# Pair-attention kernel: twenty fields appended by a transfer inside SBUF, and a second folded pair of steps in each round

## The chip, the cores and the metric

One core of one Trainium2 chip runs the kernel. The metric is the device time of one execution in microseconds (us). A profile is one profiled execution of the same program; all rows below come from it.

## What is computed

For each of 2048 batch rows, `x` has 40 fields of 64 values. Every pair of fields (780 pairs) is multiplied value by value, a small layer with ReLU gives each pair a logit, a softmax runs over the pairs, and the weighted sum of the products goes through one last vector.

```python
p = x[:, ROW, :]; q = x[:, COL, :]          # ROW, COL: the 780 pairs
inner = p * q
h = relu(einsum('bpe,he->bph', inner, W1) + b1)
logits = einsum('bph,oh->bpo', h, W2) + b2
attn = softmax(logits, axis=1)
pooled = sum(inner * attn, axis=1)
y = pooled @ Wl.T + bl
```

All tensors are float32.

## The kernel before, in words

**Tiling.** Two batch rows lie side by side in the 128 partitions (64 values each) and make a duo. A step is two duos, a chunk eight steps, a round 32 steps (four chunks). There are 512 steps, 64 chunks, 16 rounds. Below, a step is often named by its place in its round (0 to 31), and a chunk by its number n.

**Chunks.** SyncE (SP) loads the rows of a chunk with four DMAs (`load_rows`, line 284). VectorE turns them with one 32x32 block transpose (`turn`, line 637), which leaves 40 fields per duo in `xt`, at a stride of 60. Fields 0 to 19 must stand once more behind field 39, so that the shifted products can be taken without a wrap: VectorE copies them (`extend`, line 645). `scale_rows` (line 653) makes a scaled copy for the chunk's gram matrices. `TURN_AT = -6` puts the turn of chunk n behind the products of step 8n-6, `SPREAD_AT = -2` puts `extend` and `scale_rows` behind step 8n-2. There are three `xt` buffers.

**Products.** `products` (line 670) makes the products of four steps at a time from step 32 on: one instruction for each half of the pairs (line 664) and a small one between them (line 657). They go to a ring of 16 steps in `inner`. I call the four steps a group.

**TensorE.** For every step it runs the first layer of two halves (line 446, 16 matmuls each) and, one step or so behind, the score of an earlier step (line 473, 16 matmuls), which turns hidden values into logits. Behind each step 8n-3 it runs the gram matrices of chunk n (line 409). `scores_behind` lists which scores follow which step; where a step is named in `SCORE_GAPS`, none does.

**ScalarE.** It empties each half with a ReLU (line 543) out of one of three PSUM slots, which the gram matrices use in turn as well. It copies the gram matrices out (line 528), from where SP stores them to DRAM with twelve DMAs (`store_gram`, line 295). At the end of a round SP waits until the stores have landed and loads the round's gram matrices back (`load_gram`, lines 303 to 307).

**Folded pairs.** Two neighbouring steps t and t+1 can share one score: their first layers are laid out with sorted hidden units (line 427), VectorE adds the two hidden tiles with the fitting signs (`fold_hidden`, line 708), and one score serves both. From round 1 on, `FOLD_AT = [16]` makes one such pair in a round. VectorE's addition comes ahead of its products of step t+8 and waits for ScalarE's ReLU of step t+1; the shared score comes behind step t+5.

**Order.** Each engine runs its own list in order. SP's loop, once for each chunk n: wait until chunk n is turned, load the rows of chunk n+2, store the gram matrices of chunk n (which waits for ScalarE's copy of them), and behind the fourth chunk of a round load the round's gram matrices. VectorE runs, in order of steps: a folded addition, the products, the turn, `extend` and `scale_rows`, then the softmax work of the round before (step 7: a maximum that waits for ScalarE's copy of the logits; steps 13 and 14: two weighted sums).

Of the kernel before, what the change touches and what calls it, by code (L numbers as in the profile page):

```python
# [19 lines left out]
def pair_attention_kernel(nc, x, w1, b1, w2, b2, wl, bl, y):  # L20
# [9 lines left out]
    SPAN = FIELDS // 2  # L30
# [40 lines left out]
    with ExitStack() as ctx:  # L71
# [82 lines left out]
        slots_filled = sem("slots_filled")  # L154
        slots_emptied = sem("slots_emptied")
        xt_ready = sem("xt_ready")
        scaled_ready = sem("scaled_ready")
        gram_stored = [sem(f"gram_stored{s}") for s in range(2)]
        gram_loaded = sem("gram_loaded")
# [40 lines left out]
            return inner_counts[s, half]  # L200


        FOLD_AT = [16]
        FOLD_ROUND = 1
        FOLD_ADD_AT = 8
        FOLD_SCORE_AT = 5
        folded = [r * ROUND_STEPS + at for r in range(FOLD_ROUND, ROUNDS) for at in FOLD_AT]
        fold_of = {t + part: (t, part) for t in folded for part in range(2)}
        SCORE_GAPS = (13,)
        plain = [s for s in range(STEPS) if s not in fold_of]  # L210
        scores_between, scores_behind, scored = {}, {}, []
        for s in range(STEPS + 1):
# [15 lines left out]
            return sum(s < r * ROUND_STEPS for s in scored)  # L228


        TURN_AT = -6
        SPREAD_AT = -2
        GRAM_AT = -3

        gram_after = {n * CHUNK_STEPS + GRAM_AT: n for n in range(2, CHUNKS)}
        gram_after.update({3: 0, 7: 1})
        turn_after = {n * CHUNK_STEPS + TURN_AT: n for n in range(2, CHUNKS)}
        turn_after[4] = 1
        spread_after = {n * CHUNK_STEPS + SPREAD_AT: n for n in range(1, CHUNKS)}


# [36 lines left out]
        @block.sync  # L278
        def _(sp):
            def load_rows(n):  # L280
                for half in range(2):
                    for part in range(2):
                        to, of = rows_of(n, half, part, 0, BLOCKS)
                        sp.dma_start(to, of).then_inc(x_loaded[n % 2], 16)

            def store_gram(n):
                sp.wait_ge(slots_emptied, count_to("gram", n))
                r, k = n // CHUNKS_PER_ROUND, n % CHUNKS_PER_ROUND * CHUNK_STEPS
                for j in range(STEP_DUOS):
                    for half in range(2):  # L290
                        of = j * TILE + half * SPAN

                        for to, at, count in ((0, 0, FIELDS),) if half == 0 else ((0, SPAN, SPAN), (SPAN, 0, SPAN)):
                            for ab in range(2):
                                sp.dma_start(
                                    gram_dram[r, j, half, ab, k:k + CHUNK_STEPS, :, to:to + count].rearrange(
                                        "k i n -> i k n"),
                                    gram_rows[n % 2][of:of + SPAN, ab, :, at:at + count]).then_inc(
                                        gram_stored[n % 2], 16)

            def load_gram(r):
                for parity in range(2):
                    sp.wait_ge(gram_stored[parity], 16 * GRAM_STORES * CHUNKS_PER_ROUND // 2 * (r + 1))
                if r:
                    sp.wait_ge(sums_done, SUMS * r)
                for j in range(STEP_DUOS):
                    sp.dma_start(gram[:, j * SPAN * FIELDS:(j + 1) * SPAN * FIELDS],
                                 gram_dram[r, j].rearrange("h a k i n -> (h a k) (i n)")).then_inc(gram_loaded, 16)

            def load_first(half, first, last, loaded):  # L310
                for part in range(2):
                    to, of = rows_of(0, half, part, first, last)
                    sp.dma_start(to, of).then_inc(loaded, 16)

            load_first(0, 0, FIRST_BLOCKS, first_loaded)
            sp.dma_start(w1_rows[0:BLOCK, :].rearrange("r (t e) -> r t e", e=BLOCK), w1_blocks[0]).then_inc(w1_loaded, 16)
            sp.dma_start(b1_col[0:HIDDEN, :], b1.rearrange("(h o) -> h o", o=1)).then_inc(b1_loaded, 16)
            load_first(0, FIRST_BLOCKS, BLOCKS, x_loaded[0])
            sp.dma_start(wl_col[0:HIDDEN, :], wl.rearrange("o e -> e o")).then_inc(wl_loaded, 16)
            load_rows(1)  # L320
            sp.dma_start(w2_rows[:, :], w2.to_broadcast([P, HIDDEN])).then_inc(rows_loaded, 16)
            sp.dma_start(b1_rows[:, :], b1.rearrange("(o h) -> o h", o=1).to_broadcast([P, HIDDEN])).then_inc(
                rows_loaded, 16)
            for column, value in ((b2_col, b2), (bl_col, bl)):
                sp.dma_start(column[:, :], value.rearrange("(h o) -> h o", o=1).to_broadcast([P, 1])).then_inc(
                    offsets_loaded, 16)
            for n in range(CHUNKS):
                if n + 2 < CHUNKS:
                    sp.wait_ge(x_turned, n + 2)
                    load_rows(n + 2)  # L330
                store_gram(n)
                if n % CHUNKS_PER_ROUND == CHUNKS_PER_ROUND - 1:
                    load_gram(n // CHUNKS_PER_ROUND)

            sp.wait_ge(y_ready, 1)
            sp.dma_start(y_dram, y_out[:, :].rearrange("r (a k) -> r a k", a=2)).then_inc(y_stored, 16)
            sp.wait_ge(y_stored, 16)
# [287 lines left out]
        def _(dve):  # L625
            def turn(n, first, last):


                if last == FIRST_BLOCKS:
                    dve.wait_ge(first_loaded, 64)  # L630
                else:
                    dve.wait_ge(x_loaded[n % 2], 64 * (n // 2 + 1))
                if n >= XT_RING:
                    dve.wait_ge(slots_filled, count_to("gram", n - XT_RING))
                duos = slice(first * BLOCK // FIELDS, last * BLOCK // FIELDS)
                whole = xt[n % XT_RING][:, :].rearrange("p (d f) -> p d f", f=EXT)
                nc.vector.transpose(whole[:, duos, 0:FIELDS],  # L637
                                    x_rows[n % 2][:, first * BLOCK:last * BLOCK].rearrange(
                                        "p (d f) -> p d f", f=FIELDS)).then_inc(x_turned, 1)
# [7 lines left out]
            def scale_rows(n):  # L647
                if n == 1:
                    dve.wait_ge(wl_ready, 1)
                if n >= SCALED_RING:  # L650
                    dve.wait_ge(slots_filled, count_to("gram", n - SCALED_RING))
                whole = xt[n % XT_RING][:, :].rearrange("p (d f) -> p d f", f=EXT)
                nc.vector.tensor_scalar(x_scaled[n % SCALED_RING][:, :].rearrange("p (d f) -> p d f", f=FIELDS), whole[:, :, 0:FIELDS],  # L653
                                        wl_col[:, 0:1], None, ALU.mult).then_inc(scaled_ready, 1)
# [15 lines left out]
            def products(s, steps):  # L670

                n, in_chunk = s // CHUNK_STEPS, s % CHUNK_STEPS
                if s == 0:
                    dve.wait_ge(xt_ready, 1)
                elif s == FIRST_DUOS // STEP_DUOS:
                    dve.wait_ge(rest_extended, 1)
                elif in_chunk == 0:
                    dve.wait_ge(xt_ready, n + 1)
                if s >= INNER_RING:
                    dve.wait_ge(slots_filled, count_to("layer", s + steps - 1 - INNER_RING, 1))  # L680
                to = (s % INNER_RING) * STEP
                at = in_chunk * STEP_DUOS * EXT
                for half in range(2):
                    shifts_to_19(to, at, steps * STEP_DUOS, xt[n % XT_RING], half)
                    if half == 0 and (steps > 1 or s % 2 == 0):

                        shift_20(to, at, max(steps, 2) * STEP_DUOS, xt[n % XT_RING])
# [75 lines left out]
            for s in range(STEPS):  # L763
                if s - FOLD_ADD_AT in folded:
                    fold_hidden(s - FOLD_ADD_AT)
                if s in group_at:
                    products(s, group_at[s])
                if s == 12:
                    turn_vectors()
                if s == 0:  # L770
                    turn(0, FIRST_BLOCKS, BLOCKS)
                if s in turn_after:
                    turn(turn_after[s], 0, BLOCKS)
                if s in spread_after:
                    extend(spread_after[s], 0, CHUNK_DUOS)
                    scale_rows(spread_after[s])
                r, after = s // ROUND_STEPS - 1, s % ROUND_STEPS
                if r >= 0:
                    if after == MAX_AT:
                        softmax_of_round(r)  # L780
                    for j in range(STEP_DUOS):
                        if after == SUMS_AT[j]:
                            sums_of_round(r, j)
# [51 lines left out]
```

## Time and profile before

| | us |
|---|---|
| median of 3 runs (1079.04 to 1079.52) | 1079.37 |
| profiled execution, its own time | 1078.68 |
| its span, first to last instruction | 1076.9 |
| TensorE busy | 1068.5 |
| VectorE busy | 1032.9 |
| ScalarE busy | 945.6 |

The span is what the rows of the trace cover; the 1.8 us between it and the execution's own time lie outside of the instructions. Start times in rows count from the start of the span. A matmul's own duration overlaps that of its neighbours, so the pace of TensorE is read from start to start.

### The profile page before, as it was taken

The numbers are of one execution on the slowest core, as the hardware profiler recorded it, in microseconds if no ns is written. First come the engines' busy times: TensorE is split into PE (matmuls) and PEld (weight loads), VectorE is DVE, ScalarE is ACT, GpSimd is POOL, SyncE is SP. The second block draws the span as 40 slices with busy tenths as digits, with TensorE's granted clock in tenths as the row PEclk, the third lists the DMA queues.
The fourth block names the chain that finished last, engine by engine and source line by source line (L and its number), as shares of the span: only waits on it lengthen the run. The fifth ranks groups of instructions, "written<-read, shape, count | busy, mean of one in ns | idle before, by whom it ended". The sixth has DMA issues, their size and how long they took to land.

```text
span 1076.9 us, 61911 instructions
## 1 busy us (share of the span) xinstructions
PE 1068.5 (99%) x28470; PEld 527.8 (49%) x28470; DVE 1032.9 (96%) x791; ACT 945.6 (88%) x1188; POOL 17.4 (2%) x25
## 2 busy tenths in 40 slices
PE   9999999999999999999999999999999999999997
PEld 4544444444444544445445544455444444554455
DVE  8999999999999999999999999999999999999993
ACT  6889898898988989889898998989889898898986
POOL 5100000000000000000000000000000000000000
PEclk9999999999999999999999999999999999999998
DMA  4231312313213222132222322223231322313201
GB/s 63 43 71 29 70 30 37 74 31 67 44 27 70 36 63 42 29 68 44 56 40 32 66 43 61 37 33 67 40 67 31 69 34 37 74 27 70 31 13 39
DMA packets 304448, 51.28 MB, mean 48 GB/s; under 512 B 300096, under 2 KB 300096, under 8 KB 304192
## 3 DMA queue, kind: packets, MB, share of 16 engines
q1 hardware_dynamic: 302688, 47.16, 24.9%
q8 instruction: 226, 3.70, 1.4%
q10 hardware_dynamic: 1504, 0.17, 0.1%
q14 instruction: 30, 0.25, 0.1%
HBM read 34.16 MB, written 13.12 MB: 44 GB/s over the span
## 4 chain that ended last, share of the span: by engine, by line
PE 96%; DVE 3%; ACT 0%; issue 0%; POOL 0%; POOLq 0%; ACTq 0%; DVEq 0%
PE slot L446 58%; PE logit_bank L473 29%; PE slot L409 4%; PE slot L427 4%; DVE inner L664 2%; PE logit_bank L482 0%; ACT hidden L543 0%; PE slot L510 0%; DVE xt L637 0%; DVE weighted L738 0%; DVE inner L657 0%; DVE x_scaled L653 0%; ACT weight L562 0%; DVE xt L645 0%; DVE exp_bias L728 0%
## 5 line engine op out<-in xcount | busy, mean ns | idle before, releaser
L543 ACT ACTIVATE hidden<-slot,b_col 128x780 f32<-128x780 f32 x963 | 821.1, 910 | 92.1 <-PE slot L446 91.7
L664 DVE TENSOR_TENSOR inner<-xt 128x3040 f32<-128x3040 f32 (+2 forms) x276 | 849.4, 3080 | 0.8 <-ACT xt L578 0.3
L446 PE MATMUL slot<-inner,w_turned 64*32 64x390 f32 x15424 | 737.9, 488 | 0.5 <-DVE inner L664 0.4
L446 PEld LDWEIGHTS slot<-inner,w_turned 64*32 64x32 f32 x15424 | 298.5, 107 | 310.7 <-issue 253.4
L473 PE MATMUL logit_bank<-hidden,w_window 64*32 64x390 f32 x7712 | 420.4, 487 | 0.2 <-ACT hidden L540 0.2
L473 PEld LDWEIGHTS logit_bank<-hidden,w_window 64*32 64x32 f32 x7712 | 152.0, 105 | 165.5 <-ACT hidden L543 69.3
L409 PEld LDWEIGHTS slot<-xt,x_scaled 64*40 64x40 f32 x4096 | 45.8, 117 | 41.7 <-issue 40.8
L528 ACT COPY gram_rows<-slot 128x640 f32<-128x640 f32 x64 | 44.3, 693 | 19.2 <-PE slot L409 18.9
L543 ACT ACTIVATE hidden<-slot,columns 128x780 f32<-128x780 f32 x60 | 51.4, 907 | 7.6 <-PE slot L427 7.6
L637 DVE STREAM_TRANSPOSE xt<-x_rows 128x640 f32<-128x640 f32 (+1 forms) x65 | 53.7, 827 | 2.5 <-DMA x_rows<-in_r_x 2.5
L409 PE MATMUL slot<-xt,x_scaled 64*40 64x40 f32 x4096 | 53.6, 205 | 0.7 <-issue 0.4
L427 PE MATMUL slot<-inner,w_sized 64*32 64x390 f32 x960 | 46.3, 487 | 0.0
L657 DVE TENSOR_TENSOR inner<-xt 128x160 f32<-128x160 f32 (+1 forms) x136 | 41.8, 307 | 0.0
L708 DVE SCALAR_TENSOR_TENSOR hidden<-hidden,columns 128x1560 f32<-128x1560 f32 x15 | 27.6, 1843 | 13.3 <-ACT hidden L543 13.3
L653 DVE TENSOR_SCALAR x_scaled<-xt,wl_col 128x640 f32<-128x640 f32 x63 | 34.4, 547 | 0.0
L427 PEld LDWEIGHTS slot<-inner,w_sized 64*32 64x32 f32 x960 | 21.4, 107 | 17.9 <-issue 4.4
L738 DVE SCALAR_TENSOR_TENSOR weighted<-weight,gram 128x380 f32<-128x380 f32 x32 | 28.0, 874 | 0.0
L693 DVE TENSOR_REDUCE exp_bias<-logits 128x2 f32<-128x780 f32 x15 | 14.5, 964 | 9.1 <-ACT logits L550 9.1
L645 DVE COPY xt<-xt 128x320 f32<-128x320 f32 (+1 forms) x64 | 20.5, 320 | 0.6
L562 ACT ACTIVATE weight<-logits,exp_bias 128x390 f32<-128x390 f32 x30 | 18.6, 620 | 0.0
L473 PE MATMUL logit_bank<-hidden,sign_window 64*32 64x390 f32 x240 | 13.0, 487 | 0.0
L720 DVE TENSOR_SCALAR hidden<-slot,b_col 128x390 f32<-128x390 f32 x1 | 0.6, 623 | 12.5 <-PE slot L446 12.5
(56 smaller groups left out, 80.9 us busy)
## 6 DMA issues: line engine op xcount, KB each, us to landing
x_rows<-in_r_x SPq DMA_DIRECT2D x252, 80.0 KB, 2.4
gram<-gram_dram SPq DMA_DIRECT2D x32, 400.0 KB, 3.7
gram_dram<-gram_rows SPq DMA_DIRECT2D x512, 12.5 KB
gram_dram<-gram_rows SPq DMA_DIRECT2D x256, 25.0 KB
x_rows<-in_r_x ACTq DMA_DIRECT2D x2, 60.0 KB, 2.2
x_rows<-in_r_x SPq DMA_DIRECT2D x2, 60.0 KB, 2.8
x_rows<-in_r_x SPq DMA_DIRECT2D x2, 20.0 KB, 1.7
x_rows<-in_r_x ACTq DMA_DIRECT2D x2, 20.0 KB, 2.1
```

The lines of the kernel that those rows point to most:

```text
L409: last = nc.tensor.matmul(banks_of("gram", n)[j * TILE:j * TILE + FIELDS, at:at + FIELDS], x_scaled[n % SCALED_RING][rows, duo * FIELDS:(d ...
L427: last = nc.tensor.matmul(banks[to:to + QUAD, ab * BANK:ab * BANK + HALF], w1_sized[rows, part * QUAD:(part + 1) * QUAD], inner[rows, at:a ...
L446: last = nc.tensor.matmul(banks[to:to + QUAD, ab * BANK:ab * BANK + HALF], w1_turned[rows, part * QUAD:(part + 1) * QUAD], inner[rows, at: ...
L473: last = nc.tensor.matmul(logit_bank[g * QUAD:(g + 1) * QUAD, j * BANK:j * BANK + HALF], window[rows, first:first + QUAD], hidden[s % RING ...
L528: nc.scalar.copy(gram_rows[n % 2][:, :, :, :].rearrange("p a m n -> p a (m n)"), banks_of("gram", n)[:, :].rearrange("p (a n) -> p a n", a ...
L543: nc.scalar.activation(hidden[s % RING][:, half * PAIRS:(half + 1) * PAIRS].rearrange("p (a n) -> p a n", a=2), banks_of("layer", s, half) ...
L637: nc.vector.transpose(whole[:, duos, 0:FIELDS], x_rows[n % 2][:, first * BLOCK:last * BLOCK].rearrange("p (d f) -> p d f", f=FIELDS)).then ...
L653: nc.vector.tensor_scalar(x_scaled[n % SCALED_RING][:, :].rearrange("p (d f) -> p d f", f=FIELDS), whole[:, :, 0:FIELDS], wl_col[:, 0:1], ...
L657: nc.vector.tensor_tensor(window_view(inner, to + SHIFTS * SPAN, [[PAIRS, duos], [HALF, 2], [1, LAST]]), window_view(fields, at, [[EXT, du ...
L664: nc.vector.tensor_tensor(window_view(inner, to + half * HALF, [[PAIRS, duos], [SPAN, SHIFTS], [1, SPAN]]), window_view(fields, at + half ...
L708: nc.vector.scalar_tensor_tensor(out=hidden[t % RING][:, :], in0=hidden[t % RING][:, :], scalar=columns[:, 2 * QUAD:2 * QUAD + 1], in1=hid ...
L738: nc.vector.scalar_tensor_tensor(out=weighted[:, 0:main].rearrange("p (d i) -> p d i", i=SPAN), in0=weight[:, of:of + main].rearrange("p ( ...
```

## The change

`FOLD_AT` gets a second pair in each round from round 1 on, at steps 12 and 20 where one stood at 16, and `SCORE_GAPS` two places. From chunk 3 on, `extend` on VectorE goes; in its place SP issues one DMA (`copy_rest`) from `xt` to `xt`, ahead of the loads of its turn of the loop. The turn of a chunk moves four steps ahead, from 8n-6 to 8n-10. The products of a chunk's first group wait for the DMA.

```diff
+        rest_copied = [sem(f"rest_copied{s}") for s in range(2)]
...
-        FOLD_AT = [16]
+        FOLD_AT = [12, 20]
...
-        SCORE_GAPS = (13,)
+        SCORE_GAPS = (12, 20)
...
-        TURN_AT = -6
+        TURN_AT = -10
+        COPY_FROM = 3
...
-        turn_after = {n * CHUNK_STEPS + TURN_AT: n for n in range(2, CHUNKS)}
-        turn_after[4] = 1
+        turn_after = {n * CHUNK_STEPS + TURN_AT: n for n in range(COPY_FROM, CHUNKS)}
+        turn_after.update({4: 1, 10: 2})
...
+            def copy_rest(n):
+                whole = xt[n % XT_RING][:, :].rearrange("p (d f) -> p d f", f=EXT)
+                sp.dma_start(whole[:, :, FIELDS:EXT], whole[:, :, 0:SPAN]).then_inc(
+                    rest_copied[n % 2], 16)
...
             for n in range(CHUNKS):
+                sp.wait_ge(x_turned, n + 2)
+                if n >= COPY_FROM:
+                    copy_rest(n)
                 if n + 2 < CHUNKS:
-                    sp.wait_ge(x_turned, n + 2)
                     load_rows(n + 2)
                 store_gram(n)
...
                 if n >= XT_RING:
                     dve.wait_ge(slots_filled, count_to("gram", n - XT_RING))
+                    dve.wait_ge(inner_ready, inner_to((n - XT_RING + 1) * CHUNK_STEPS - 1, 1))
...
+                if n >= COPY_FROM:
+                    dve.wait_ge(x_turned, n + 2)
...
+                elif in_chunk == 0 and n < COPY_FROM:
+                    dve.wait_ge(xt_ready, n + 1)
                 elif in_chunk == 0:
-                    dve.wait_ge(xt_ready, n + 1)
+                    dve.wait_ge(rest_copied[n % 2], 16 * ((n - COPY_FROM) // 2 + 1))
...
                 if s in spread_after:
-                    extend(spread_after[s], 0, CHUNK_DUOS)
+                    if spread_after[s] < COPY_FROM:
+                        extend(spread_after[s], 0, CHUNK_DUOS)
                     scale_rows(spread_after[s])
```

## Rows read from the trace of the kernel before

**Rows 1.** The page: busy time by engine, and the chain that ended last, by engine

```profile
PE 1068.5 (99%) x28470; PEld 527.8 (49%) x28470; DVE 1032.9 (96%) x791; ACT 945.6 (88%) x1188; POOL 17.4 (2%) x25
...
PE 96%; DVE 3%; ACT 0%; issue 0%; POOL 0%; POOLq 0%; ACTq 0%; DVEq 0%
```

**Rows 2.** Busy time by stretch, one round: stretch, length, busy us of each engine (instructions)

```profile
526.80:593.00 66.20, 66.20 (x1784) 32.65 (x1776) 64.39 (x49) 59.00 (x75) 0.00 (x0) 1.00 0.27 47
```

**Rows 3.** Waits of VectorE: waiting line, releaser, us in total, times, longest

```profile
DVE hidden L708 <- ACT hidden L543: 13.3, 13, 1.3
...
DVE exp_bias L693 <- ACT logits L550: 9.1, 12, 1.0
```

**Rows 4.** Timeline of TensorE, steps 0, 18, 19, 21, 24, 28, then 0 of later rounds

```profile
538.91 1.52 PE L446 MATMUL slot<-inner,w_turned 64*32 64x390 f32 x32
...
575.50 2.99 PE L446 MATMUL slot<-inner,w_turned 64*32 64x390 f32 x64
578.31 0.89 PE L473 MATMUL logit_bank<-hidden,w_window 64*32 64x390 f32 x16
...
582.27 0.86 PE L473 MATMUL logit_bank<-hidden,w_window 64*32 64x390 f32 x16
582.92 0.87 PE L473 MATMUL logit_bank<-hidden,sign_window 64*32 64x390 f32 x16
...
588.43 1.54 PE L446 MATMUL slot<-inner,w_turned 64*32 64x390 f32 x32
...
596.30 1.54 PE L446 MATMUL slot<-inner,w_turned 64*32 64x390 f32 x32
...
605.11 1.52 PE L446 MATMUL slot<-inner,w_turned 64*32 64x390 f32 x32
...
737.54 1.55 PE L446 MATMUL slot<-inner,w_turned 64*32 64x390 f32 x32
```

**Rows 5.** Timeline of ScalarE: the ReLUs of steps 18 and 19

```profile
576.54 3.32 ACT L543 ACTIVATE hidden<-slot,b_col 128x780 f32<-128x780 f32 x4 [0.26 <-PE slot L446]
```

**Rows 6.** Timeline of VectorE: the folded addition, group 24, the end of the round

```profile
576.32 1.84 DVE L708 SCALAR_TENSOR_TENSOR hidden<-hidden,columns 128x1560 f32<-128x1560 f32 x1 [0.99 <-ACT hidden L543]
578.08 3.32 DVE L664 TENSOR_TENSOR inner<-xt 128x3040 f32<-128x3040 f32 x1
...
592.22 0.32 DVE L645 COPY xt<-xt 128x320 f32<-128x320 f32 x1
592.45 0.55 DVE L653 TENSOR_SCALAR x_scaled<-xt,wl_col 128x640 f32<-128x640 f32 x1
592.92 3.32 DVE L664 TENSOR_TENSOR inner<-xt 128x3040 f32<-128x3040 f32 x1
...
599.62 0.84 DVE L637 STREAM_TRANSPOSE xt<-x_rows 128x640 f32<-128x640 f32 x1
```

**Rows 7.** The page's groups: the copy that goes

```profile
L645 DVE COPY xt<-xt 128x320 f32<-128x320 f32 (+1 forms) x64 | 20.5, 320 | 0.6
```

**Rows 8.** Timeline of SP's DMA issues: one round's end, and the latest one

```profile
585.33 4.77 SPq L295 DMA_DIRECT2D gram_dram<-gram_rows  x12
591.30 0.82 SPq L307 DMA_DIRECT2D gram<-gram_dram  x2
592.16 2.62 SPq L284 DMA_DIRECT2D x_rows<-in_r_x  x4
...
727.51 4.19 SPq L284 DMA_DIRECT2D x_rows<-in_r_x  x4
```

**Rows 9.** DMA: the page's queue and landings (us); x_rows' landings; landings from 592 to 597.5

```profile
q1 hardware_dynamic: 302688, 47.16, 24.9%
...
gram<-gram_dram SPq DMA_DIRECT2D x32, 400.0 KB, 3.7
...
DMA to landing us min/median/max: 1.7/2.4/5.3
...
x_rows<-in_r_x SPq DMA_DIRECT2D x4, 80.0 KB, 3.9
```

## Prediction

> **What bounds the kernel now.** I read the page first: its busy times and its chain of waits. TensorE is busy all but 8 us of the span and holds 96% of the chain [rows 1]. Then the table of stretches for one round: TensorE fills it, VectorE works 64.4 us of 66.2, ScalarE 59.0 [rows 2]. So TensorE sets the time, with VectorE 1.8 us a round behind it. The list of VectorE's waits says where those 1.8 us go: 13.3 us on the ReLU ahead of a folded addition, 9.1 us on the copy of the logits [rows 3]. Both are waits of an engine that is ahead. How far ahead is read by laying its timeline beside TensorE's: the products of a round's first group start at 592.92 [rows 6], TensorE takes that step up at 605.11 [rows 4]. I call this lead: 12.2 us. A group takes 6.7 us (592.92 to 599.62 [rows 6]), and its last product must be there when TensorE begins the second half of the group's first step, 0.66 us after the first. So a lead under about 6.1 us (6.7 - 0.66, and a little for the signal) stalls TensorE.
>
> **TensorE's part.** One more folded pair a round takes one score away. Two scores in a row start 0.65 us apart (582.27, 582.92 [rows 4]); a step without extras has three such pieces in 1.97 us, 0.656 each. From round 1 on there are 15 rounds: 15 x 0.656 = 9.8 us less.
>
> Some of it comes back. A step without a score feeds ScalarE two halves in 1.3 us, while four ReLUs in a row take 3.32 us, 0.83 each [rows 5]. Where the pair is now, step 18 has no score, and the score behind step 19 starts 2.81 us after step 18 (575.50 to 578.31 [rows 4]) instead of 4 x 0.656 = 2.62: 0.19 us late, because it waits for the ReLU of the step just before. The present gap at step 13 lets scores run one step late and does not show such a wait. After the change I list by hand which steps get no score: 1, 12, 14, 20, 22, and 2, 17, 25 get two. At 14 and 22 the same thing happens as at 18 now; at 12 and 20 the next score is an old one and waits for nothing. So two waits of 0.19 us replace one: 15 x 0.18 = 2.7 us back. Bounds: nothing, or another 0.2 us for each gap (6 us over all). Net from TensorE: -7.1 us, a round of 65.7 us instead of 66.17.
>
> **VectorE's part.** The added folded addition holds the engine 1.76 us (576.32 to 578.08 [rows 6]). The copy that goes lasts 320 ns [rows 7], but the next instruction starts 0.23 us after it did (592.22, 592.45 [rows 6]), since the two overlap; four a round give 0.93 us. VectorE's round becomes 64.35 + 1.76 - 0.93 = 65.2 us, under TensorE's 65.7 by 0.5 us. All VectorE edits are hidden as long as the lead holds. The moved turn costs the same 0.8 us four steps earlier; its rows were loaded two chunks before, and its new wait (products of a chunk three back) and the new wait of `scale_rows` (a turn eight steps back) are met long before. The waits on ReLU and logits cannot bind: they hold a lead of 10 us or more, and the lead will be less.
>
> **SP's part, the dangerous one.** The copy is issued where the loads are now, so its time is known. At a round's end SP stores gram matrices from 585.33, waits for them, loads the round's from 591.30, and is free at 592.16 [rows 8]. There the copy for the next round's first group goes out, while VectorE now starts that group at 592.92: it will have to wait, and behind the wait on VectorE stand the products of the whole round. TensorE needs the step at 605.11, 12.9 us after the issue. In all 15 rounds after the first this distance is 12.7 to 12.9 us in six, 11.5 to 12.2 in six, and 10.0 to 10.5 in three (727.51 to 737.54 [rows 8, 4]), where stores and gram loads dragged. At the other chunks there is no gram load, the distance is mostly 13 to 15 us, and the copy does not bind.
>
> When does it land? 128 partitions x 16 duos make 2048 pieces of 80 bytes. The queue's packets took 24.9% of 16 engines' 1076.9 us for 302,688, 14.2 ns each [rows 9]; so the copy is 2048 x 14.2 / 16 = 1.8 us of transfer. No row shows a transfer inside SBUF. Alone, it would be like a load of rows, 2.4 us. At the round's end the gram loads are ahead of it: 3.7 us each, the second issued at about 591.7, so until 595.4, then up to 1.8 us: 595.9 to 597.2, or 3.7 to 5.0 us after issue; the loads of rows that now stand in this place land in 3.9 [rows 9]. I take 4.8 us, near the upper end, as the copy is 2048 packets and one such load (80 KB in pieces of 128 bytes) is 640. Ends: 2.4 us, and 7.1 (the slowest load of rows, 5.3, and 1.8).
>
> So VectorE's lead at a round's first group becomes at most 12.9 - 4.8 = 8.1 us, 5.2 in the worst round. How much is needed over the round? Counted from the round's start, TensorE will reach step 24 at 48.5 us (now 588.43 - 538.91 = 49.5 [rows 4]; two scores fewer before it, two waits more) and step 28 at 57.0; VectorE reaches these groups at 48.8 and 57.2 (now 578.08 - 526.7 = 51.4, less 1.8 of waits, less three copies; then a group and an addition). The lead there is 0.3 us smaller than at the round's start, so 6.4 to 6.5 us must be there at the start. Between 8.1 and 6.5 nothing shows; VectorE just waits its 0.5 us a round at the copy. In the three late rounds 10.0 to 10.5 - 4.8 = 5.2 to 5.7 us is short by 1.3, 1.0 and 0.8 us: 3.0 us of stalls.
>
> **Sum:** -9.8 + 2.7 + 3.0 = -4.1 us against the profiled execution's 1078.68, 1074.6; that execution stands 0.7 us under the median of the runs, so 1075.3 us in their terms. Start and end of the kernel stay: the first round has no pair, and chunks 0 to 2 keep their copy on VectorE.
>
> **Rivals.** *First, on the other side: the copy lands late.* Place: the first group of each round, TensorE waiting for its products. By the same sum over the 15 rounds, a copy that lands 1 us later (5.8) stalls 7.7 us in all, which gives back all of the net 7.1: 1080. 2 us later (6.8) it stalls 19 us: 1091. It decides from 5.7 us on. For it: SP is in order and the copy stands behind twelve stores at 0.4 us an issue and the gram loads; an SBUF to SBUF transfer of 80-byte pieces has no row. Against: nearly all of the queue's packets are this small and go at 14 ns.
>
> The Trainium skill, "DMA: Bandwidth & Descriptors", section Specifications, says that below 512 B the DMA engines read, modify and write; if that doubled the copy's packet time, by estimate 1.8 us more, the copy would land at 6.6 us and the time be about 1089. The same page, in "Why small descriptors are slow (HBM only)", excepts transfers from SBUF to SBUF from the penalty, with which the 14 ns would stand.
>
> *Second, the score's time is given back elsewhere.* VectorE's margin is 0.5 us a round. If the dropped copies free nothing (0.93 us a round), VectorE needs 66.1 us, as TensorE does now, and the time stays within a microsecond or two of today's: 1078. The same comes out if the gaps cost 0.4 us each instead of 0.19. Against: the copy stands in VectorE's queue with a start of its own, and the gap at 18 measures the wait.
>
> *Third, nothing binds:* copies at 3.7 us and no stalls give -7.1, 1072.3; with gaps that cost nothing, 1069.6.
>
> **How the numbers follow.** A measurement of this kernel can tell about 0.2% (2.2 us) from no change, so faster is under 1077.2 and slower above 1081.5. My forecast, with few stalls, has 0.52, the third rival being its good end; 0.10 more goes to the same case with some 3 us more of stalls, which ends within 0.2%. The second rival has 0.08, also within. The late copy has 0.27, of which I put nearly all above 1081.5, since one microsecond decides and the unknown is as large; other mishaps, slower too, 0.03. That makes faster 0.52, same 0.18, slower 0.30. The range runs from 1070, where neither gaps nor copies cost anything, to 1088, a copy about 1.7 us late; beyond lie the slowest landing (7.1 us) and worse. The forecast's own range is 1070 to 1079.
>
> **What would show it.** Right: 452 plain scores (7232 matmuls) and 30 shared ones; the waits of the folded addition and of the maximum gone from VectorE's list, in their place a wait of its products on the DMA at rounds' starts, about 0.5 us each; a round of 65.7 us from start to start in most rounds; the copy at the round's end landing in 4 to 5 us; TensorE waiting for products in a few rounds only. Wrong: landings over 5.7 us at rounds' ends, or TensorE waiting for VectorE in every round; a copy binding at the second to fourth chunk of a round; scores behind steps 15 and 23 late by much over 0.2 us.

## The result, and the profile after

The changed kernel takes 1087.18 us (median of 4 runs, 1086.6 to 1088.53), the kernel before 1079.2 (4 runs, 1078.14 to 1079.52): a ratio of 1.0077, 95% interval 1.006 to 1.0095. It is slower by 8 us. The prediction had "faster" as the likeliest case, at 1075.3 us; its range to 1088 still held the time.

The profiled execution took 1087.75 us (span 1085.9). Its page, busy times and the chain by engine, then two groups of section 5, and the queue and the copy of sections 3 and 6:

```profile
PE 1072.0 (99%) x28230; PEld 535.4 (49%) x28230; DVE 1043.8 (96%) x745; ACT 945.7 (87%) x1188; POOL 17.6 (2%) x25
...
q1 hardware_dynamic: 428592, 57.15, 33.2%
...
PE 86%; DVE 4%; DMA 4%; SPq 3%; issue 2%; ACT 1%; POOL 0%; DVEq 0%; POOLq 0%; ACTq 0%
...
L676 DVE TENSOR_TENSOR inner<-xt 128x3040 f32<-128x3040 f32 (+2 forms) x276 | 849.6, 3091 | 26.0 <-DMA xt<-xt 24.5
...
L482 PE MATMUL logit_bank<-hidden,w_window 64*32 64x390 f32 x7232 | 400.0, 488 | 0.3 <-ACT hidden L549 0.3
...
xt<-xt SPq DMA_DIRECT2D x61, 160.0 KB, 3.5
```

Against [rows 1], TensorE has 240 matmuls fewer, as meant, and yet the chain has gained DMA, SP's queue and "issue": 9% of it was not there before. VectorE's time inside one undisturbed round, and its waits (line, releaser, us in total, times, longest):

```profile
543.86:609.85 65.99, 65.99 (x1769) 31.12 (x1760) 65.26 (x45) 58.88 (x75) 0.00 (x0) 1.00 0.36 58
```

```profile
DVE inner L676 <- DMA xt<-xt: 24.5, 13, 4.1
```

The waits of [rows 3] are gone and one on the copy has taken their place, 1.9 us each. VectorE needs 65.26 us in this round, as worked out ahead (65.2), but the round lasts 65.99 us, not 65.7: even where nothing is late, most of the expected gain is missing (a round took 66.17 us before).

**Where the time went.** I took TensorE's timeline of both kernels, from the first layer of step 0 to that of step 511, and subtracted from each step's distance to the next 0.656 us for each of its pieces and 0.90 for gram matrices. What remains is waiting. The difference between the two kernels, in us:

| term | predicted | measured |
|---|---|---|
| 15 scores less | -9.8 | -9.8 |
| waits where a step has no score | +2.7 | +7.0 |
| TensorE waits for products at rounds' first groups | +3.0 | +5.4 |
| pauses and small hold-ups, mostly steps 21 to 23 | 0 | +5.5 |
| the first 32 steps | 0 | +1.4 |
| sum | -4.1 | +9.5 |

The two executions lie 9.1 us apart. The next paragraphs show the three larger terms, the experiments test them.

**Scoreless steps.** TensorE at steps 12 to 15 of one round (a step's 32 matmuls, or 64 where two steps have no score between them), then ScalarE beside it:

```profile
701.47 2.98 PE L436 MATMUL slot<-inner,w_sized 64*32 64x390 f32 x64
704.21 0.89 PE L482 MATMUL logit_bank<-hidden,w_window 64*32 64x390 f32 x16
705.03 0.83 PE L418 MATMUL slot<-xt,x_scaled 64*40 64x40 f32 x64
705.79 3.00 PE L455 MATMUL slot<-inner,w_turned 64*32 64x390 f32 x64
708.61 0.89 PE L482 MATMUL logit_bank<-hidden,w_window 64*32 64x390 f32 x16
```

```profile
702.50 3.32 ACT L552 ACTIVATE hidden<-slot,columns 128x780 f32<-128x780 f32 x4 [0.25 <-PE slot L436]
...
706.84 3.32 ACT L552 ACTIVATE hidden<-slot,b_col 128x780 f32<-128x780 f32 x4 [0.23 <-PE slot L455]
```

From 705.79 to 708.61 it is 2.82 us where four pieces need 2.62: the wait behind step 14 that was foreseen. But 701.47 to 704.21 is 2.74, 0.12 too long, and that was not. No score waits there. The second half of step 13 needs the PSUM slot that the first half of step 12 left, as there are three. TensorE would begin it at 701.47 + 3 x 0.656 = 703.44; ScalarE's first ReLU began at 702.50 and takes 0.83 to 0.9, so the slot is free at about 703.4, and the signal takes some more. Over the rounds this is 0.14 us at steps 13 and 21, and 0.19 at 15 and 23: 0.66 a round, where before it was about 0.2.

**Late products.** The end of a round: SP's issues, VectorE, TensorE at steps 0 and 1.

```profile
655.88 6.75 SPq L302 DMA_DIRECT2D gram_dram<-gram_rows  x12
663.97 0.82 SPq L314 DMA_DIRECT2D gram<-gram_dram  x2
664.84 0.61 SPq L290 DMA_DIRECT2D xt<-xt  x1
```

```profile
670.73 3.33 DVE L676 TENSOR_TENSOR inner<-xt 128x3040 f32<-128x3040 f32 x1 [3.87 <-DMA xt<-xt]
```

```profile
675.84 0.92 PE L455 MATMUL slot<-inner,w_turned 64*32 64x390 f32 x16
...
677.58 0.89 PE L455 MATMUL slot<-inner,w_turned 64*32 64x390 f32 x16 [0.82 <-DVE inner L676]
```

SP is held by the stores and the gram load, the copy goes out at 664.84 and the products start 5.9 us later; 6.7 us of products then reach past 676.5, where TensorE wants its second half. Five rounds lose 0.4 to 1.5 us this way. Over all 61 copies the landing is:

```profile
DMA to landing us min/median/max: 3.2/3.5/6.0
```

At the rounds' ends where the products waited it is 4.7 to 6.0 us, and the distance from issue to TensorE's need 10.5 to 13.3, against 11.8 to 16 elsewhere.

**Pauses.** One of them, at step 22 of a round (TensorE), and what the DMA queues moved from 720.5 to 722.6:

```profile
721.40 0.83 PE L418 MATMUL slot<-xt,x_scaled 64*40 64x40 f32 x64
722.16 0.86 PE L455 MATMUL slot<-inner,w_turned 64*32 64x390 f32 x10
723.66 2.90 PE L455 MATMUL slot<-inner,w_turned 64*32 64x390 f32 x54 [0.64 <-issue]
```

```profile
q8 instruction: 1, 0.02, 3.9%
```

TensorE stops after 10 of 16 matmuls of one half, for which no data can be missing. The one transfer around is a 16 KB packet of an instruction queue, from 720.92 to 722.24, 6.2 us behind the one before it (714.68); in the median they come 4.6 us apart. TensorE goes on 1.4 us after it has landed. In the sums below I count as pauses the steps, from round 1 on, that take over 0.2 us longer than the same step of most rounds, without the waits for products: 3.8 us here; the rest of the 5.5 us is smaller.

The packets are TensorE's own instructions: the trace has 225 of them and 57,568 instructions of TensorE, one for 256. With these numbered in order of start, 38,593 stand ahead of the matmul at 723.66, which is 193 more than a multiple of 256. Gaps over 0.6 us from one matmul to the next that no wait for VectorE explains stand 23 times in the traces of this document, in nine kernels, and all 23 have 193 to 195 more than a multiple of 256 ahead of them. I then took every such place in all 15 traces. TensorE came to one less than 0.9 us behind a packet's landing 29 times, and each time its next matmul was 0.37 us or more behind the last. Where the packet had landed 1.4 us before or longer, 2966 times, 45 show over 0.3 us. I conclude from these places and times that in a pause TensorE waits for its next 256 instructions, though the trace does not name which packet brings which.

### The profile page after: what moved, and what is told of

It is laid out like the page before. It is cut to its first block, busy times and chain, and to the rows that moved or that the text cites. A ratio compares the mean times of both kernels' runs of the same rounds, so it can differ in the third digit from the quotient of the medians.

```text
span 1085.9 us, 61507 instructions
## 1 busy us (share of the span) xinstructions
PE 1072.0 (99%) x28230; PEld 535.4 (49%) x28230; DVE 1043.8 (96%) x745; ACT 945.7 (87%) x1188; POOL 17.6 (2%) x25
## 3 DMA queue, kind: packets, MB, share of 16 engines
q1 hardware_dynamic: 428592, 57.15, 33.2%
## 4 chain that ended last, share of the span: by engine, by line
PE 86%; DVE 4%; DMA 4%; SPq 3%; issue 2%; ACT 1%; POOL 0%; DVEq 0%; POOLq 0%; ACTq 0%
PE slot L455 49%; PE logit_bank L482 25%; PE slot L436 8%; PE slot L418 4%; DVE inner L676 3%; DMA xt<-xt 3%; SPq L302 2%; DMA gram_dram<-gram_rows 1%; PE logit_bank L491 0%; SPq L314 0%; ACT gram_rows L537 0%; ACT hidden L552 0%; DVE inner L669 0%; DVE xt L647 0%; PE slot L519 0%
## 5 line engine op out<-in xcount | busy, mean ns | idle before, releaser
L552 ACT ACTIVATE hidden<-slot,b_col 128x780 f32<-128x780 f32 x903 | 770.3, 910 | 112.4 <-PE slot L455 111.6
L455 PE MATMUL slot<-inner,w_turned 64*32 64x390 f32 x14464 | 702.6, 489 | 5.7 <-DVE inner L676 3.5
L482 PE MATMUL logit_bank<-hidden,w_window 64*32 64x390 f32 x7232 | 400.0, 488 | 0.3 <-ACT hidden L549 0.3
L552 ACT ACTIVATE hidden<-slot,columns 128x780 f32<-128x780 f32 x120 | 99.5, 912 | 7.4 <-PE slot L436 7.4
L436 PE MATMUL slot<-inner,w_sized 64*32 64x390 f32 x1920 | 89.9, 490 | 0.0
L436 PEld LDWEIGHTS slot<-inner,w_sized 64*32 64x32 f32 x1920 | 36.8, 106 | 46.1 <-issue 40.1
L722 DVE SCALAR_TENSOR_TENSOR hidden<-hidden,columns 128x1560 f32<-128x1560 f32 x30 | 55.2, 1839 | 0.0
L482 PE MATMUL logit_bank<-hidden,sign_window 64*32 64x390 f32 x480 | 27.2, 487 | 0.0
L482 PEld LDWEIGHTS logit_bank<-hidden,sign_window 64*32 64x32 f32 x480 | 10.9, 107 | 8.9 <-issue 6.7
L559 ACT COPY logits<-logit_bank 128x780 f32<-128x780 f32 x15 | 12.1, 807 | 0.0
```

Source lines behind the costliest of these rows:

```text
L436: last = nc.tensor.matmul(banks[to:to + QUAD, ab * BANK:ab * BANK + HALF], w1_sized[rows, part * QUAD:(part + 1) * QUAD], inner[rows, at:a ...
L455: last = nc.tensor.matmul(banks[to:to + QUAD, ab * BANK:ab * BANK + HALF], w1_turned[rows, part * QUAD:(part + 1) * QUAD], inner[rows, at: ...
L482: last = nc.tensor.matmul(logit_bank[g * QUAD:(g + 1) * QUAD, j * BANK:j * BANK + HALF], window[rows, first:first + QUAD], hidden[s % RING ...
L552: nc.scalar.activation(hidden[s % RING][:, half * PAIRS:(half + 1) * PAIRS].rearrange("p (a n) -> p a n", a=2), banks_of("layer", s, half) ...
L722: nc.vector.scalar_tensor_tensor(out=hidden[t % RING][:, :], in0=hidden[t % RING][:, :], scalar=columns[:, 2 * QUAD:2 * QUAD + 1], in1=hid ...
```

## The experiments

Ratios are to the kernel before, beside which each ran. Three theories went in: A, late copies, gaps and a slower start each carry a part of the loss; B, VectorE's own work is the bound once the second addition is in; C, the copy's traffic keeps instructions from TensorE.

| run | median us | ratio | 95% interval |
|---|---|---|---|
| e1_copy_only | 1082.6 | 1.0035 | 1.0022 to 1.0049 |
| e2_folds_only | 1080.35 | 1.0016 | 1.0007 to 1.0026 |
| e3_copy_early | 1081.48 | 1.0024 | 1.0014 to 1.0034 |
| e4_no_rest | 1080.23 | 1.0018 | 1.0009 to 1.0027 |
| e8_gaps_only | 1082.8 | 1.0036 | 1.0023 to 1.0048 |
| e6_early_gaps | 1074.57 | 0.9959 | 0.9945 to 0.9972 |
| e7_early_folds11 | 1071.36 | 0.9929 | 0.9917 to 0.9942 |
| e10_folds11_vector | 1078.22 | 0.9992 | 0.9983 to 1.0 |
| e11_shift64 | 1081.63 | 1.0033 | 1.002 to 1.0045 |
| e11_shift128 | 1084.75 | 1.0061 | 1.0047 to 1.0075 |
| e13_after_folds11 | 1102.72 | 1.0219 | 1.0197 to 1.024 |
| e14_folds17 | 1070.61 | 0.9918 | 0.9905 to 0.9931 |
| e15_unlock | 1083.95 | 1.0048 | 1.0035 to 1.0061 |

**The copy alone** (one pair, as before):

```diff
-        FOLD_AT = [12, 20]
+        FOLD_AT = [16]
-        SCORE_GAPS = (12, 20)
+        SCORE_GAPS = (13,)
```

> The transfer alone: FOLD_AT and SCORE_GAPS as before, the rest as in the changed kernel. Theory A (late copies, gaps and a slower start make up the loss): no score is saved and no gap added, so 1079.2 us plus the start's 1.4 us plus stalls at rounds' first groups. The copy lands there 5.2 to 5.9 us after issue, the four late rounds stall 1.1 to 1.5 us each: 1085 us, range 1083 to 1088, with TensorE waiting for products at step 0 of a few rounds. Rival B (VectorE's own work is the bound once a second addition is in): VectorE has 2.7 us to spare a round here, so at most the start's loss shows: 1080.6 us or less. Rival C (the transfer's traffic starves TensorE of instructions): the pauses of TensorE that end in nothing the profile shows are there too, another 3 to 5 us: 1088 us and up.

Measured +0.35%, 3.9 us: 1082.6 lies between the numbers, just under theory A's range (1083) and 2 us over B's bound. The same accounting gives 4.3 us of late products, in three rounds and not four, about 1 us at the start, and no pauses, against C. So the transfer in this place costs time by itself, but not all of it.

**The pairs alone** (on the kernel before, copy on VectorE):

```diff
-        FOLD_AT = [16]
+        FOLD_AT = [12, 20]
-        SCORE_GAPS = (13,)
+        SCORE_GAPS = (12, 20)
```

> The second folded pair alone, with the copy on VectorE as before. Theory A: 15 x 0.656 = 9.8 us saved, 15 x 0.47 = 7.0 us of waits at the gaps given back, 1076.4 us if VectorE keeps its lead; its round is 64.35 + 1.76 = 66.1 us against 66.0 of TensorE, so the lead shrinks by 0.1 us a round and up to 2 us come on top: 1076 to 1079. Rival B: VectorE's 66.1 us a round plus its waits bind from the second or third round on: 1079 to 1082. Rival C: no pauses of TensorE at steps 22 and 23, since the transfer is not there; under A they may stay, as the steps without scores do.

A miss for theory A: 1080.35, slower than before by 1.6 us. The number lies in B's range, but not by B's cause: no products are late, though VectorE is busy 65.9 us of a 66.0 us round. The scoreless steps cost what they cost in the changed kernel, and 4.1 us go in pauses at steps 21 to 23, though this kernel has no transfer inside SBUF. What the scores save, gaps and pauses take back. Copy and pairs alone add up to 5.5 us, together they cost 8. Late products are 1.1 us of this difference (5.4 for 4.3); that VectorE has less to spare behind a late copy with both would explain them, but no run shows it by itself.

**The copy issued a chunk's turn earlier**, ahead of SP's stores:

```diff
-                sp.wait_ge(x_turned, n + 2)
-                if n >= COPY_FROM:
-                    copy_rest(n)
                 if n + 2 < CHUNKS:
+                    sp.wait_ge(x_turned, n + 2)
                     load_rows(n + 2)
+                if COPY_FROM <= n + 1 < CHUNKS:
+                    sp.wait_ge(x_turned, n + 3)
+                    copy_rest(n + 1)
                 store_gram(n)
```

> The changed kernel with SP's copy of chunk n+1 issued ahead of the stores of chunk n's gram matrices instead of behind them. Theory A: the 5.5 us of late products at rounds' first groups go, gaps and start stay: 1081.7 us, range 1080 to 1083; VectorE waits for no copy, and its lead grows until the folded additions hold it. Rival B (VectorE's work binds): no change, 1086 to 1088. Rival C (traffic starves TensorE): late products go, pauses stay, as under A.

Measured 1081.48. The late products are gone, though a copy still takes up to 5.8 us to land (view of the tile `xt`), and VectorE waits for ScalarE again, as an engine that is ahead does:

```profile
DMA to landing us min/median/max: 3.2/3.8/5.8
```

```profile
DVE hidden L723 <- ACT hidden L553: 11.4, 14, 0.9
...
DVE exp_bias L708 <- ACT logits L560: 3.4, 6, 1.2
```

So the place in SP's queue made the copy late, not its duration. The undisturbed round is still 65.99 us, and 4.2 us of pauses remain.

**No transfer at all.** `copy_rest(n)` and the wait for it go; from chunk 3 on the products take whatever stands in the twenty appended fields, so part of the pairs' products is not computed.

> The changed kernel without the transfer and without the wait for it; from chunk 3 on the products take whatever stands in the appended twenty fields from chunks 0 to 2, so the output is not the reference's. Theory A: no late products (5.5 us less), 1081.7 us, or 1.0 less if part of the start's loss is the transfer's. Rival B: VectorE's work is the same, so 1085 or more. Rival C: the pauses at steps 22 and 23 go as well, another 4 to 5 us: 1076 to 1078.

1080.23 us. The profiled execution, at 1083.26 one of the longest of eleven, has 4.8 us of pauses with no transfer in SBUF, so C falls; VectorE's work is the same and the time is 7 us shorter, so B falls. What is left when the copy is free is the gaps and the pauses.

**Only the gaps moved:** `SCORE_GAPS = (13, 21)`, all else as in the changed kernel.

> The changed kernel with SCORE_GAPS at 13 and 21 in place of 12 and 20, so that the gram matrices stand between the two steps without a score (13 and 14, 21 and 22). Theory A (the waits of TensorE for ScalarE at steps without a score eat the gain): ScalarE's copy of the gram matrices is shorter than their matmuls and lets it catch up, so the waits of 0.66 us a round fall by about 0.2 us: 3 us less, 1084 us, if pauses and late copies stay. Rival (these waits are a fixed price of a step without a score): no change, 1086 to 1088.

1082.8, 4.4 us less than the changed kernel. TensorE at steps 13 to 15:

```profile
568.63 1.52 PE L436 MATMUL slot<-inner,w_sized 64*32 64x390 f32 x32
570.09 0.83 PE L418 MATMUL slot<-xt,x_scaled 64*40 64x40 f32 x64
570.84 3.00 PE L455 MATMUL slot<-inner,w_turned 64*32 64x390 f32 x64
573.66 0.89 PE L482 MATMUL logit_bank<-hidden,w_window 64*32 64x390 f32 x16
```

From 568.63 to 570.84 it is 2.21 us, two pieces and gram matrices (1.31 + 0.90), with no wait: the gram matrices stand between the scoreless steps 13 and 14, and ScalarE catches up. The wait of 0.2 us behind step 14 stays (570.84 to 573.66, 2.82). The gaps cost 0.39 us a round, a round lasts 65.71 us, what the prediction had counted on, and the pauses are down to 1.1 us. At the rounds' first groups the late products grow to 7.2 us, as TensorE now needs them sooner.

**Both mended:** the early copy, the gaps at 13 and 21, and `scale_rows` ahead of the next chunk's turn in VectorE's list.

```diff
-        SCORE_GAPS = (12, 20)
+        SCORE_GAPS = (13, 21)
...
+                if s in spread_after:
+                    if spread_after[s] < COPY_FROM:
+                        extend(spread_after[s], 0, CHUNK_DUOS)
+                    scale_rows(spread_after[s])
                 if s in turn_after:
                     turn(turn_after[s])
-                if s in spread_after:
-                    if spread_after[s] < COPY_FROM:
-                        extend(spread_after[s], 0, CHUNK_DUOS)
-                    scale_rows(spread_after[s])
```

> Copy issued ahead of the stores, scores left out at 13 and 21, and scale_rows ahead of the turn in VectorE's order. Theory A: 1081.5 us of the copy issued early, less 3 us for the gaps and 0.3 to 0.7 for the start: 1077.5 us, range 1075.5 to 1079.5. Rival: gaps are a fixed price: 1080.5 to 1082.

1074.57 us: faster than before, and better than expected, as the pauses fell to 1.6 us. This is near the time that the prediction gave to the change (1075.3), but not by its sum: no products are late here, and where it had 3.0 us for them, 3.4 us went at the start and in small hold-ups.

**Other places for the pairs.** On the early copy and `scale_rows` first: `FOLD_AT = [11, 19]`, `SCORE_GAPS = (7, 16)`.

> Copy issued ahead of the stores, scale_rows ahead of the turn, folded pairs at 11 and 19 and gaps at 7 and 16, so that the steps without a score are 1, 7, 13 and 21, never two within three steps, and two of them carry the gram matrices. Theory A: 9.8 us of scores saved and nearly no waits at gaps (under 0.1 us a round): 1070 to 1072 us if the pauses at steps 21 to 23 go too, 1074 to 1075 if they stay. Rival B (VectorE, 65.2 us a round, binds): its round is below TensorE's 65.4 by 0.2 us only, so any wait on VectorE costs: 1076 to 1079. Rival on the shared score: at step 16 it needs VectorE's addition, which comes ahead of group 20; with a lead under 7.4 us at the round's start TensorE waits for it.

1071.36, a round of 65.48 us. The same pairs and gaps on the kernel before, with the copy left on VectorE:

> The same places of folds and gaps (11 and 19; 7 and 16) with the copy of the twenty fields on VectorE as before and no transfer. Theory A: TensorE would need 65.4 us a round, VectorE needs 64.35 + 1.76 = 66.1, so VectorE binds after a round or two: 1078 to 1080 us, with TensorE waiting for products or for the folded additions in every round. Rival (VectorE's copy is hidden anyway): as the run with the transfer, 1070 to 1075.

1078.22. A round takes 66.03 us with VectorE busy for 65.93 of it, and TensorE waits for products all along (waits of TensorE's loads and matmuls):

```profile
PEld slot L427 <- DVE inner L664: 14.2, 15, 1.9
...
PE slot L427 <- DVE inner L664: 4.1, 11, 1.2
```

This is the second rival's case, VectorE's margin used up, made on purpose: without the transfer the second pair brings 1 us (0.9992). And the same pairs and gaps on the changed kernel, copy where it was:

> The changed kernel with folded pairs at 11 and 19 and gaps at 7 and 16 alone; the copy stays behind the stores, the turn ahead of scale_rows. Theory A: the gap waits and pauses go as in the run with the early copy (1071.4 us), the late copies stay and cost 5 to 9 us, since the lead is as short and the shared score at step 16 wants 7.4 us of it: 1077 to 1081 us. Rival (late copies cost only because of the gaps): 1071 to 1074.

A clear miss, 1102.72. Waits of the two engines:

```profile
DVE inner L676 <- DMA xt<-xt: 40.4, 15, 4.6
...
PEld slot L436 <- DVE inner L676: 32.4, 24, 1.9
PE slot L436 <- DVE inner L676: 16.1, 20, 1.2
```

A pair at 19 and 20 lies across two groups; its folded first layer wants the next group's products a step, 2 us, earlier, and the round after a late copy has no lead to pay for that: TensorE loses 0.9 us at step 16 in eight of the 15 rounds and 1.46 at step 19 in ten. I had costed the pairs' place as if the lead were that of the early copy. The last one keeps both pairs within a group, on top of the both-mended kernel: `FOLD_AT = [17, 20]`, `SCORE_GAPS = (7, 13)`, the folded addition seven steps behind instead of eight.

> Copy issued early, scale_rows ahead of the turn, folded pairs at 17 and 20, gaps at 7 and 13, VectorE's additions seven steps behind their pair, so ahead of groups 24 and 28. No pair reaches over the end of a group of four steps here, as 11 and 12, and 19 and 20 did. Theory A: no score at 1, 7, 13 and 21, so nearly no waits at gaps; no stall of the folded layers in the first rounds: 1070 to 1071.5 us, a round of 65.5 us. Rival (a lead of 9 us is too short for the additions two groups later): waits of TensorE at steps 22 or 25, 1073 or more.

1070.61 us, 0.9918 of the kernel before: the best of all, by 16.6 us against the change as made. Its page, and two rounds' starts on TensorE (65.48 us apart):

```profile
PE 1059.6 (99%) x28230; PEld 560.7 (52%) x28230; DVE 1044.0 (98%) x745; ACT 944.6 (88%) x1188; POOL 17.7 (2%) x25
...
PE 98%; DVE 1%; DMA 0%; issue 0%; ACT 0%; ACTq 0%; DVEq 0%
...
L677 DVE TENSOR_TENSOR inner<-xt 128x3040 f32<-128x3040 f32 (+2 forms) x276 | 847.1, 3086 | 0.8 <-ACT xt L588 0.3
```

```profile
141.09 1.52 PE L456 MATMUL slot<-inner,w_turned 64*32 64x390 f32 x32
...
206.57 1.52 PE L456 MATMUL slot<-inner,w_turned 64*32 64x390 f32 x32
```

DMA is gone from the chain and the products wait for the copy nowhere. The pauses come to 1.8 us.

**The pauses.** Two theories on what makes the instructions late: they come where the packets of the instruction queue fall in the round, or they belong to the pattern of gaps. On the early copy I put waits that are met at once into TensorE's list, 64 or 128 behind its warm-up, to shift the packets, then one in each step from step 32 on, to change their number in a round.

```diff
+            for _ in range(64):
+                pe.wait_ge(ident_ready, 2)
```

> The changed kernel with the copy issued early, and 64 waits on a signal that has long come ahead of TensorE's first layer, which shift the rest of its instructions by 64. In the traces so far TensorE takes 3589 instructions a round with two pairs, 14 x 256 and 5 over, while the instruction queue's transfers of 16 KB come once in about 256 of them; with one pair it is 3621. Theory P (the pauses at steps 21 to 23 hang on where these transfers fall in the round): the pauses move to other steps or go; with the early copy's 1081.5 us as base, 1077.5 us if they go, 1081.5 if they only move. Rival Q (the pauses belong to the second pair's gap itself): they stay at steps 21 to 23 of several rounds, 1081 to 1082.

> The same with 128 such waits. Theory P: pauses at other steps than 21 to 23 than with 0 or 64 waits, or none: 1077.5 us if none. Rival Q: at steps 21 to 23 again, 1081 to 1083.

1081.63 and 1084.75. The added waits make half as many instructions in the traces: 32 and 64 more than with the early copy alone. With 64 waits the pauses are 2.8 us, most of it still at steps 21 to 23. With 128 they are 1.7 us, half of it at steps 5 and 30, and the waits themselves delay TensorE's first layer (9.04 us, for 5.70). The pauses did shrink, but one profiled execution of each is too little to tell the theories apart.

> The changed kernel with the copy issued early (1081.5 us) and one more wait on a signal long come, at each step of TensorE from round 1 on: 3621 instructions a round, as with one pair, in place of 3589. Theory P (pauses come where a 16 KB transfer of the instruction queue is late, and 3589, 14 x 256 and 5 over, keeps the place the same from round to round): the pauses no longer gather at steps 20 to 23 but come at changing steps and fewer: 1077.5 to 1080 us. Rival Q (they belong to the second pair's gap): at steps 21 to 23 again, 1081 to 1083.

1083.95. The profiled execution has 4.5 us of pauses at steps 21 to 23, in rounds 1, 11, 12, 14 and 15. But the edit did not do what it was for. The first lines of the two pages, with the early copy alone and with this edit:

```profile
span 1079.9 us, 61507 instructions
span 1081.3 us, 61508 instructions
```

One instruction more is there, not 480: the added waits became no instructions of their own, and a round still has 3589 of TensorE. One of the pauses (instruction packets from 843.28 and 850.74, 7.5 us apart):

```profile
852.03 0.85 PE L456 MATMUL slot<-inner,w_turned 64*32 64x390 f32 x5
853.26 2.19 PE L456 MATMUL slot<-inner,w_turned 64*32 64x390 f32 x43 [0.38 <-issue]
```

So whether the number of instructions in a round holds the pauses at these steps was not tested. By itself it does not make them: the kernels with the gaps or pairs elsewhere have 3589 a round too, and their pauses come to 1.8 us or less. Of the 23 pauses above, 22 ended 1.2 to 1.6 us after a packet had landed, and 19 of these packets had started 5 to 7.7 us behind the one before. The distance alone does not make a pause either: the kernel before has 12 packets over 6 us behind the one before, and no such pause. What makes a packet late stays open.

## Why the prediction was wrong

**The step that failed** is TensorE's part, in the sentence "at 12 and 20 the next score is an old one and waits for nothing". I asked what the score behind a gap waits for and not what the first layer waits for. Two halves without a score in between reach the third PSUM slot before ScalarE has emptied it: 0.14 us at steps 13 and 21. With the 0.19 that was foreseen at 15 and 23, the term measured 7.0 us where I had 2.7. My bounds, up to another 0.2 us for each gap, held it, and at 0.33 us a gap it is not far from the 0.4 us at which the second rival has the gain used up. I took too low a value, because the old gap at 13 shows no wait. It has gram matrices behind it, which I did not ask about. The run with only the gaps moved shows it.

**The late copies** were the right mechanism, mis-sized: 5.4 us for 3.0. Taken was a landing of 4.8 us; where products waited it was 4.7 to 6.0. The limit of 5.7 us, from which the first rival decides, was passed in a few rounds only, so that rival came true in part. In no round did the copy bind at the second to fourth chunk. The wait of the products was not 0.5 us but 1.9 on average.

**Not in the sum at all** were the pauses and hold-ups (+5.5), put at nothing without a row on TensorE's instructions, and the start (+1.4). For the start, the turn of chunk n+1 and `scale_rows` of chunk n now fall behind the same products, turn first, and at step 13 the gram matrices waited for the scaled copy: 0.9 us, for 0.2 before. I had listed that turn as "the same 0.8 us four steps earlier" and not asked what it is put ahead of. The rest of that term, steps 0 to 4, is no more than the scatter between executions.

**What held:** the scores (-9.8); VectorE's round, 65.26 against 65.2; its waits on ReLU and logits gone; the price of VectorE's margin, 66.03 us where it binds, for 66.1 by the second rival; SP's loop as the dangerous place. No single term turned the sign: the gain was 9.8 us, and four terms of 1.4 to 7.0 us stood against it. That the range held the time was luck: its upper end stood for a copy 1.7 us late, and of the 13.6 us between the forecast sum and the measured one the copies are 2.4.

On the packets: the queue has 125,904 more than before, and the time of all of them rose from 24.9% of 16 x 1076.9 us [rows 9] to 33.2% of 16 x 1085.9. That is 1478 us more, 11.7 ns for each added packet, against 14.2 for those that were there. The Trainium skill, "DMA: Bandwidth & Descriptors", section "Why small descriptors are slow (HBM only)", excepts transfers within SBUF from the penalty of small pieces, and the trace agrees so far: the added packets were no dearer. Nor do they differ from packets of their size to DRAM: the queue's 80-byte packets took 10.4 ns in the mean before, when all were stores to DRAM, and 10.9 after. The doubled packet time by the page's section Specifications, from which the estimate of 6.6 us came, is not there. The landings of 4.7 to 6.0 us stand where two loads of 400 KB went out just ahead of the copy; at the other chunks it was 3.2 to 5.2.

## What to carry to other kernels

Where a step on the critical engine gets shorter, ask for each thing that it takes in turn (score's input, PSUM slot, instruction) whether it is free that much sooner; a gap that costs nothing today may owe that to what stands behind it. A transfer that replaces a copy belongs in its queue ahead of everything that waits, and not behind it. And a saving of under 1% spread over hundreds of steps needs each edit alone on the chip, because several losses of 0.1 to 0.2 us a step outweigh it. Whether an edit did what it was for is counted in the trace: waits put in at 480 steps became one instruction.

## What was not expected of the hardware

TensorE can stop in the middle of a half, with all its data there, for 0.4 to 1.4 us. It does so at one place in every 256 of its instructions, when it gets there less than 0.9 us behind the landing of a 16 KB packet of the instruction queue. In the kernel before no two matmuls lay over 0.45 us apart in this way; in the profiled executions of the changed kernel and its relatives with gaps at 12 and 20 the pauses take 1.7 to 4.8 us. And a copy of 2048 pieces of 80 bytes inside SBUF lands in 3.2 us at best, which is also its median in the best kernel, and in up to 6.0 in the changed kernel, behind two loads of 400 KB. With the early copy, where four loads of rows stand just ahead, it was up to 5.8, so what stretches a landing is not isolated.
